# A macaron block's attention: PSUM banks split into two pairs for row maxima and three banks for scores

## The edit

The units get four banks, used as two pairs, and VectorE reduces a pair with one instruction; the scores get three banks in rotation, so that the exponentials and the score matmuls count banks modulo three. The order in a key tile changes, and the output bank moves from the fifth to the fourth bank.

```diff
-    BANKS = 3
+    BANKS, PAIR = 4, 2
-    ORDER = "MSSMSMSMV"
+    ORDER = "MMSSMMSSV"
+    SCORE_BANKS = 3
@@ ScalarE
-    nc.scalar.activation(probs[...][...], ps_s[:, c], ACT.Exp,
+    bank = ((g * KT + kt) * 4 + c) % SCORE_BANKS
+    nc.scalar.activation(probs[...][...], ps_s[:, bank], ACT.Exp,
                          scale=float(DH) ** -0.5).then_inc(exped, 1)
@@ VectorE
-                def unit(g, k):
-                    n, bank = ring.next()
-                    qt, kb = unit_of(g, k)
-                    dve.wait_ge(bank_full, n + 1)
-                    nc.vector.tensor_reduce(mx[:, g % SLOTS, kb, qt:qt + 1], ps_b[:, bank, :], AX.X, ALU.max).then_inc(bank_free, 1)
+                def pair(g, k):
+                    (n, bank), _ = ring.next(), ring.next()
+                    (qt, kb), (other, _) = unit_of(g, k), unit_of(g, k + 1)
+                    to = mx[:, g % SLOTS, kb:kb + 2, qt] if other == qt else mx[:, g % SLOTS, kb, qt:qt + 2]
+                    dve.wait_ge(bank_full, n + Ring.PAIR)
+                    nc.vector.tensor_reduce(to, ps_b[:, bank:bank + Ring.PAIR, :], AX.X, ALU.max).then_inc(bank_free, 1)
...
-                        for j in range(4):
+                        for j in range(0, 4, Ring.PAIR):
                             k = LEAD + 4 * kt + j
                             if k < UNITS and g + 1 < ND:
-                                unit(g + 1, k)
+                                pair(g + 1, k)
...
                             if (kt, j) in NORMALISE_AT and g >= 1:
                                 Normaliser(nc, m, ps_o, g - 1).step(dve, NORMALISE_AT[kt, j])
@@ TensorE, unit
-                    if n >= Ring.BANKS:
-                        pe.wait_ge(bank_free, n + 1 - Ring.BANKS)
+                    if n >= Ring.BANKS and n % Ring.PAIR == 0:
+                        pe.wait_ge(bank_free, (n - Ring.BANKS) // Ring.PAIR + 1)
@@ TensorE, score
-                            if g * KT + kt >= 1:
-                                pe.wait_ge(exped, (g * KT + kt - 1) * 4 + c + 1)
-                            nc.tensor.matmul(ps_s[:, c], ...
+                            n = (g * KT + kt) * 4 + c
+                            if n >= SCORE_BANKS:
+                                pe.wait_ge(exped, n + 1 - SCORE_BANKS)
+                            nc.tensor.matmul(ps_s[:, n % SCORE_BANKS], ...
```

More of the change, by code:

```diff
@@ L1068, in next, with pairs @@
         return n, n % self.BANKS
+    def pairs(self):
+        return self.n // self.PAIR
 def project_heads(nc, m, to, tile, alone):
@@ L1138, in attend_phase @@
         ps = ctx.enter_context(nc.psum_tensor("ps", [P, 8, 512], F32))
-        ps_s = ps[:, 0:4]
-        ps_o, ps_b = ps[:, 4], ps[:, 5:5 + Ring.BANKS]
+        ps_s = ps[:, 0:SCORE_BANKS]
+        ps_o, ps_b = ps[:, SCORE_BANKS], ps[:, SCORE_BANKS + 1:SCORE_BANKS + 1 + Ring.BANKS]
         ps_p = ps_b.rearrange("p r (t d) -> p r t d", d=D)
@@ L1260, in _ @@
                                 act.wait_ge(pv_done, g * KT + kt + 1 - PROBS // DUO)
-                            nc.scalar.activation(probs[(DUO * kt + c // 2) % PROBS][:, c % 2 * 512:(c % 2 + 1) * 512], ps_s[:, c], ACT.Exp,
+                            bank = ((g * KT + kt) * 4 + c) % SCORE_BANKS
+                            nc.scalar.activation(probs[(DUO * kt + c // 2) % PROBS][:, c % 2 * 512:(c % 2 + 1) * 512], ps_s[:, bank], ACT.Exp,
                                                  scale=float(DH) ** -0.5).then_inc(exped, 1)
@@ L1273, in rest_of @@
                     nc.vector.tensor_tensor(rest[:, n % 2], ps_job(n), parts[n % PART_RING][0][:], ALU.subtract).then_inc(rested, 1)
-                def unit(g, k):
-                    n, bank = ring.next()
-                    qt, kb = unit_of(g, k)
-                    dve.wait_ge(bank_full, n + 1)
-                    nc.vector.tensor_reduce(mx[:, g % SLOTS, kb, qt:qt + 1], ps_b[:, bank, :], AX.X, ALU.max).then_inc(bank_free, 1)
+                def pair(g, k):
[4 more added lines that the diff above has]
+                    nc.vector.tensor_reduce(to, ps_b[:, bank:bank + Ring.PAIR, :], AX.X, ALU.max).then_inc(bank_free, 1)
                 def minus_max(g):
-                    dve.wait_ge(bank_free, ring.n)
+                    dve.wait_ge(bank_free, ring.pairs())
                     if g >= 1:
@@ L1304, in _ @@
                     rest_of(n)
-                for k in range(UNITS):
-                    unit(0, k)
+                for k in range(0, UNITS, Ring.PAIR):
+                    pair(0, k)
                 minus_max(0)
-                for k in range(LEAD):
+                for k in range(0, LEAD, Ring.PAIR):
                     if k == LEAD_TURN:
                         turn_neg(0)
-                    unit(1, k)
+                    pair(1, k)
                 for g in range(ND):
                     for kt in range(KT):
-                        for j in range(4):
+                        for j in range(0, 4, Ring.PAIR):
                             k = LEAD + 4 * kt + j
                             if k < UNITS and g + 1 < ND:
-                                unit(g + 1, k)
+                                pair(g + 1, k)
                             if k >= UNITS and g + 2 < ND:
-                                unit(g + 2, k - UNITS)
-                            if kt == TURN_AT and j == 1 and g + 1 < ND:
+                                pair(g + 2, k - UNITS)
+                            if kt == TURN_AT and j == 0 and g + 1 < ND:
                                 turn_neg(g + 1)
@@ L1397, in project_early @@
                         pe.wait_ge(m.out_moved, (ND - 1) * OUT_MOVES * 16)
-                        pe.wait_ge(bank_free, ring.n)
+                        pe.wait_ge(bank_free, ring.pairs())
                     for t in range(2):
@@ L1450, in _ @@
                             e = c // 2
-                            if g * KT + kt >= 1:
-                                pe.wait_ge(exped, (g * KT + kt - 1) * 4 + c + 1)
-                            nc.tensor.matmul(ps_s[:, c], K[g % SLOTS][:, e * S + kt * P:e * S + (kt + 1) * P],
+                            n = (g * KT + kt) * 4 + c
+                            if n >= SCORE_BANKS:
+                                pe.wait_ge(exped, n + 1 - SCORE_BANKS)
+                            nc.tensor.matmul(ps_s[:, n % SCORE_BANKS], K[g % SLOTS][:, e * S + kt * P:e * S + (kt + 1) * P],
                                              Q[g % SLOTS][:, c * 512:(c + 1) * 512], start=True, stop=True).then_inc(scored, 1)
```

## The program it belongs to

```python
qkv = jnp.einsum('bte,fe->btf', x, w_qkv).reshape(b, t, 3, 16, 16)
q, k, v = (qkv[:, :, 0], qkv[:, :, 1], qkv[:, :, 2])
scores = jnp.einsum('bihd,bjhd->bhij', q, k) * 16 ** -0.5
weights = jax.nn.softmax(scores, axis=-1)
attn = jnp.einsum('bhij,bjhd->bhid', weights, v)
out = jnp.einsum('btf,ef->bte', attn.transpose(0, 2, 1, 3).reshape(b, t, 256), w_out)
# and around it
x = x + 0.5 * ffn(layernorm(x))
x = x + attention(layernorm(x))
x = x + 0.5 * ffn(layernorm(x))
```

## Baseline

| | before |
|---|---|
| time, median of three | 714.42 us |
| span of the profiled execution, slowest core | 736.5 us |
| PE busy (TensorE matmuls) | 675.0 us, 92% |
| DVE busy (VectorE) | 576.0 us, 78% |
| ACT busy (ScalarE) | 409.2 us, 56% |
| L1279, reductions for the maxima | 512, 323.7 us, 682 ns of one |
| L1261, exponentials | 2 x 256, 132.2 and 131.8 us, 604 ns of one |
| L1381 and L1454, unit and score matmuls | 512 each, 196.4 and 169.0 us |
| granted TensorE clock, 300 to 600 us | 1.00 of full speed |

### One profiled run, no edit

One profiled execution on the slowest core, in us unless ns is written; L12 is line 12 of the kernel. 1 busy time (PEld: TensorE's weight loads), 2 busy tenths in 40 slices (PEclk: granted clock), 3 DMA queues, 4 the chain that ended last, 5 costly groups with the idle time before them and its releaser, 6 DMA issues. The chain is left out here.

```text
span 736.5 us, 9503 instructions; the slowest of 8 cores (730.4 to 736.5 us)
## 1 busy us (share of the span) xinstructions
PE 675.0 (92%) x3152; PEld 316.0 (43%) x3152; DVE 576.0 (78%) x1059; ACT 409.2 (56%) x785; POOL 140.9 (19%) x152
## 2 busy tenths in 40 slices
PE   0568999999989799999999999999999999878997
PEld 0435666666753462233332323232323222255675
DVE  5998777787636889899999999999999941188973
ACT  2545333334354421777777777777777789734431
POOL 2574344444214500000000000000000000013321
PEclk9687888888888995999999999999999999978999
DMA  8100000000005650003021030300300000000001
GB/s 238 51 0 5 1 0 1 0 2 0 1 2 144 164 143 4 1 2 65 8 51 23 2 66 6 59 16 2 70 2 2 8 2 8 0 1 1 1 15 43
DMA packets 16657, 22.28 MB, mean 30 GB/s; under 512 B 4128, under 2 KB 12448, under 8 KB 16352
## 3 DMA queue, kind: packets, MB, share of 16 engines
q1 hardware_dynamic: 16608, 21.67, 11.6%
HBM read 14.75 MB, written 5.77 MB: 28 GB/s over the span
## 5 line engine op out<-in xcount | busy, mean ns | idle before, releaser
L1279 DVE TENSOR_REDUCE row_max<-ps 128x1 f32<-128x512 f32 x512 | 323.7, 682 | 33.0 <-PE ps L1381 32.2
L1381 PE MATMUL ps<-K,Q 96*128 96x512 bf16 x512 | 196.4, 394 | 4.0 <-DVE row_max L1279 1.7
L1454 PE MATMUL ps<-Q,K 99*128 99x512 bf16 x512 | 169.0, 383 | 0.6 <-DMA Q<-neg_turned 0.6
L1261 ACT ACTIVATE y<-ps 128x512 f32<-128x512 f32 x256 | 132.2, 604 | 58.1 <-PE ps L1454 58.1
L1261 ACT ACTIVATE yT<-ps 128x512 f32<-128x512 f32 x256 | 131.8, 604 | 44.3 <-PE ps L1454 44.3
L905 PE MATMUL ps_gu_f<-w_ffn,zT_f 128*128 128x352 f32 x384 | 139.3, 523 | 1.8 <-ACT zT_f L701 0.9
L1381 PEld LDWEIGHTS ps<-K,Q 96*128 96x128 bf16 x512 | 50.1, 98 | 154.5 <-DVE row_max L1279 94.6
L905 PEld LDWEIGHTS ps_gu_f<-w_ffn,zT_f 128*128 128x128 f32 x384 | 81.8, 219 | 47.2 <-issue 6.5
L1454 PEld LDWEIGHTS ps<-Q,K 99*128 99x128 bf16 x512 | 49.1, 99 | 62.8 <-ACT y L1261 10.1
L1389 PE MATMUL ps<-yT,V 128*32 128x512 f32 x512 | 68.2, 605 | 0.5 <-ACT yT L1261 0.5
L1389 PE MATMUL ps<-y,V 128*32 128x512 f32 x512 | 68.2, 604 | 0.0
(11 more groups left out here) (128 smaller groups left out, 610.1 us busy)
## 6 DMA issues: line engine op xcount, KB each, us to landing
k_parts<-qk_part SPq DMA_DIRECT2D x24, 128.0 KB
K<-k_parts SPq DMA_DIRECT2D x7, 384.0 KB, 5.9
x_res<-in_x SPq DMA_DIRECT2D x2, 1024.0 KB, 11.0
K<-k_parts SPq DMA_DIRECT2D x7, 256.0 KB, 6.5
q_parts<-qk_part SPq DMA_DIRECT2D x12, 128.0 KB
Q<-q_parts SPq DMA_DIRECT2D x7, 192.0 KB, 3.3
out<-x_res SPq DMA_DIRECT2D x4, 256.0 KB, 2.0
Q<-q_parts SPq DMA_DIRECT2D x7, 128.0 KB, 2.4
```

Source lines behind the costliest of these rows:

```text
L1261: nc.scalar.activation(probs[(DUO * kt + c // 2) % PROBS][:, c % 2 * 512:(c % 2 + 1) * 512], ps_s[:, c], ACT.Exp, scale=float(DH) ** -0.5) ...
L1279: nc.vector.tensor_reduce(mx[:, g % SLOTS, kb, qt:qt + 1], ps_b[:, bank, :], AX.X, ALU.max).then_inc(bank_free, 1)
L1381: nc.tensor.matmul(ps_b[:, bank, :], Q[g % SLOTS][0:PRODUCTS, qt * P:(qt + 1) * P], K[g % SLOTS][0:PRODUCTS, at:at + 512], start=True, sto ...
L1454: nc.tensor.matmul(ps_s[:, c], K[g % SLOTS][:, e * S + kt * P:e * S + (kt + 1) * P], Q[g % SLOTS][:, c * 512:(c + 1) * 512], start=True, s ...
```

## Timing with the edit

Change in run time: +1.5%.

The changed kernel takes 725.21 us (median of four runs, 723.66 to 726.03), the kernel before 714.34 us beside it: the ratio is 1.0150, 95% interval 1.0131 to 1.0169, so 9.4 to 12.1 us. The difference is 1.5%, under 2% but clear of no change.

What follows compares the result with a forecast made beforehand. The prediction took TensorE to set the time through attention. Its terms, 6 us (tiles with maxima) + 9 (tiles without) + 4 (transpose) - 1 (merged reductions), summed to +18 us: 732 us, range 721 to 741.

Steps and rivals of the forecast that it cites:

- Slower, by tiles without units: 20 tiles without maxima: the fourth score waits for its own tile's first exponential, 1.97 us becoming about 2.4; 9 us lost.
- Slower, by the transpose: Transpose emptying the output bank follows a pair of reductions, so its tile's value block waits; 0.65 us in six groups, 4 us.
- Tiles with units lose 0.06 us each, 6 us: 108 tiles with maxima: the fourth score, due 1.08 us after the first, comes about 0.06 us late; 6 us lost.
- the start of the fourth score: In a key tile: 1.06 to 1.16 us after the first score, after its exponential and the weight load.
- The saving on VectorE is slack: Merging two reductions saves about 0.1 us a pair on VectorE, which has slack while TensorE sets the time.
- the 1 us ahead of them: Last units before the first scores: the only place where merged reductions can shorten the path, by about 1 us.
- The way to the other side: Bank waits on VectorE pace tiles with maxima: over 20 us back, about 710 us; faster was given 0.06.

## Review

### Why the prediction held, and which term of its sum did not

The change made the kernel 10.9 us slower, and the main cause is that with three score banks the fourth score of a key tile can't start before the tile's own first exponential has freed its bank, 1.08 us after the first score. In the 20 tiles that have no units left, nothing fills that time: they take 2.40 us in place of 1.97, some 7.5 us of the 10.9. A second wait, for a transpose that now stands behind a pair of reductions on VectorE, costs 4.5 us more, and about 1 us comes back elsewhere. Giving the scores a fourth bank in those tiles alone took 7.6 us off the stage from first to last exponential (362.5 to 354.9 us), and three banks put into the kernel before added 7.2 us to it (352.1 to 359.3).

Point by point:

- **Slower, by tiles without units: right.** The forecast was 9 us, 0.45 us in each of 20 tiles, from the fourth score's wait for its own tile's first exponential. Each lost 0.43, and 7.5 us reached the end, because the last group's first tile had been waiting 0.6 us for a load anyway and the last value block waits for the last exponential in either kernel.
- **Slower, by the transpose: right.** The transpose that empties the output bank moved from behind one reduction to behind a pair, and the value block of that tile waits for it. The forecast was 4 us in six groups; it was 0.75 us in each, 4.5 us. With the transpose put ahead of the pair the stage from first to last exponential fell from 362.5 to 357.8 us. With this and the fourth bank together it took 350.0 us, 2.0 less than before the change (1.1 of it from first to last value block), so these two waits are all that the change costs.
- **Tiles with units lose 0.06 us each, 6 us: wrong.** The step that failed was the start of the fourth score, put at 1.06 to 1.16 us after the first, against the 1.08 us that other matmuls fill in between. The 0.06 does not follow from these bounds: their middle gives 0.03 us, 3 us in 108 tiles, and only the upper one a loss of 0.08. The upper bound added the weight load of 0.1 us behind the wait. The trace shows the weight load released 1.07 us after the first score (400.79 to 401.86) and the matmul starting in its slot, without idle time on TensorE. Such a tile went from 2.842 to 2.834 us, 0.8 us less over a hundred. With the fourth score one slot nearer, at four slots, it started 1.07 us after the first, the tiles grew to 3.05 us and the stage to 384.2, so the wait is there, and five slots, 1.09 us, just cover it.
- **The saving on VectorE is slack: right for the key tiles; the 1 us ahead of them is not borne out.** A pair takes 1218 ns where two reductions took 2 x 682, VectorE is busy for 18 us less, and its wait for TensorE in a tile grew from 0.30 to 0.48 us. The 1 us was to come from the last units ahead of the first key tile. Its first matmul now starts 9.20 us after the reduction that ends the first group's maxima, and 9.32 before (means of 8 cores): 0.1 us, because it waits for the load of these maxima and not for the units. Farther ahead the cores of one kernel differ by over 3 us, which would hide such a gain.
- **The way to the other side**, that VectorE's banks paced the tiles with units and the pairs would give 20 us back, is refuted by those tiles: they became shorter by 0.008 us each.

Together: +7.5 + 4.5 - 0.8 = 11.2 us from first to last value block, and 10.9 us with the 0.3 us of the stretch ahead of it, on the two cores compared; the forecast was 9 + 4 + 6 - 1 = 18 us. Slower was given 0.90, and it was slower, by 1.5%. The time lay in the range of 721 to 741 us near its lower end, and the distance from 732 is nearly all the term for the tiles with units. The other three terms were off by -1.5, +0.5 and +0.7 us and all but cancelled, which is luck.

The Trainium skill's page "Perfetto Trace Analysis", section "Matmul Optimizations", advises to see that all 8 PSUM banks are used. The tiles without units agree: there the units' banks held nothing for the maxima, three banks made a score wait, and one of the idle banks given to the scores took 7.6 us off. The same page of the Trainium skill, section "Matmuls", says that independent matmul groups should rotate through different banks so that their evacuation overlaps the next group's matmuls. The trace bears that out for a tile with units, where other matmuls cover the 1.08 us; for one without, three banks for four scores did not suffice.

### What to carry to other kernels

When a buffer is taken from a ring, look for the stretch in which the neighbouring work has run out: the wait that the neighbour covers in most tiles stands bare there, and the buffers that the neighbour held lie idle. Before merging two instructions on an engine with slack, list what else stands in that engine's order behind the first of them, for whoever waits for that moves back by the length of the second. When a wait comes out about as long as the work that covers it, as here with 1.06 to 1.16 us against 1.08, carry it through the sum as a range that starts at nothing: a single value of 0.06 us a tile put 6 us into this forecast where the runs had none.

### What the runs showed of the hardware

- The weight load of 0.10 us behind a wait did not delay its matmul: in the traces both start together (608.08 and 608.08). The fourth score starts 1.07 to 1.08 us after the first wherever it is stalled, outright (607.00 to 608.08) or between units with four slots (401.76 to 402.83), and 1.09 us after it in its slot.
- Reducing 128 x 1024 elements in one instruction over two banks takes 1218 ns, 536 more than 128 x 512; by that difference, as an estimate, 146 ns of the 682 do not grow with the length. Back to back the saving is less: four units took 2.54 us as four reductions and 2.36 as two, 0.09 us a pair.
- Tiles with units take 2.834 us in all kernels with pairs and the order MMSSMMSSV, and 2.842 with single reductions and MSSMSMSMV, three score banks or four. Which of the two, pairs or order, is worth the 0.008 us was not tried.
